# A graph-layer kernel on one core: x loaded in four pieces, the second variance on ScalarE, running maxima in fp16, and the gathers on GpSimd regrouped

## The diff under test

x_pb is loaded in four pieces, each queued ahead of one of the first four chunks, where it was two pieces, the second one behind chunk 0. The credits on which the pair buffers start (pair_done, pair_used) are given at the start of the DVE and PE programs, where they were given after strip 0. The squares and their sum for the second layer norm move from two DVE instructions to four ACT activations with an accumulated output; two small copies that keep maxima move from DVE to ACT. The running maximum of a strip is written in fp16 and turned by a matmul with an fp16 identity. On POOL the windows of gathers are cut by column (14, 14, 14, 14, 4) where they were 12, 16, 16, 12 and 4; the feature store comes ahead of the candidate fetch; and of the last strip's eight fetches half come before the last window and half behind it.

```diff
...
 QUAD = 32
+X_PARTS = ((0, 2), (2, 3), (3, 5), (5, 8))
 FA = D + 2 * HEADS
...
 SPAN = 8192
-WINDOWS = ((11, 0, 3), (12, 3, 7), (13, 7, 11), (14, 11, 14), (15, 14, 15))
+WINDOWS = ((11, 0, 14), (12, 14, 28), (13, 28, 42), (14, 42, 56), (15, 56, 60))
 EARLY = 14 * TB
...
         node = sb("node", [P, NB], I32)
-        runmax = sb("runmax", [P, W])
+        runmax = sb("runmax", [P, W], F16)
+        ident16 = sb("ident16", [P, P], F16)
         top_cls = sb("top_cls", [P, TB, 8])
...
         x_b2_done = sem("x_b2_done")
-        x_in = [sem(f"x_in{k}") for k in range(2)]
+        x_in = [sem(f"x_in{k}") for k in range(len(X_PARTS))]
         x_tq_in = sem("x_tq_in")
...
         x1_done = sem("x1_done")
+        h1_centred = sem("h1_centred")
         var_done = sem("var_done")
...
         cand_done = sem("cand_done")
-        top_kept = sem("top_kept")
+        third_kept = sem("third_kept")
+        lead_kept = sem("lead_kept")
         best_done = sem("best_done")
...
 
-            load_x(0, 0, 2 * CB)
-            sp.dma_start(slot(0), adj_t[0]).then_inc(chunk_in[0], 16)
-            load_x(1, 2 * CB, NB)
-            for n in range(1, RING):
+            for n, (g0, g1) in enumerate(X_PARTS):
+                load_x(n, g0 * CB, g1 * CB)
                 sp.dma_start(slot(n), adj_t[n]).then_inc(chunk_in[n], 16)
...
 
-            def fetch_candidates(s):
-                pool.wait_ge(cls_row_done, s + 1)
-                pool.sem_inc(pool_past, 1)
-                for k in range(TB):
+            def fetch_rows(k0, k1):
+                for k in range(k0, k1):
                     for g in range(CLS):
...
 
+            def fetch_candidates(s):
+                pool.wait_ge(cls_row_done, s + 1)
+                pool.sem_inc(pool_past, 1)
+                fetch_rows(0, TB)
+
             def gather(w, t0, t1):
+
+                pool.wait_ge(best_done, (t1 + TB - 1) // TB)
                 for t in range(t0, t1):
...
                 add_b2(s + 1)
+                store_agg(s - 1)
                 fetch_candidates(s)
-                store_agg(s - 1)
-            for w, (known, s0, s1) in enumerate(WINDOWS):
+            for w, (known, t0, t1) in enumerate(WINDOWS):
                 if known + 1 < S:
                     add_b2(known + 1)
+                if w:
+                    pool.wait_ge(got[w - 1], 16 * (WINDOWS[w - 1][2] - WINDOWS[w - 1][1]))
+                store_agg(known - 1)
                 if known < S - 1:
                     fetch_candidates(known)
-                if w:
-                    pool.wait_ge(got[w - 1], 16 * TB * (WINDOWS[w - 1][2] - WINDOWS[w - 1][1]))
-                store_agg(known - 1)
+                else:
+                    pool.wait_ge(cls_row_done, S)
+                    fetch_rows(0, TB // 2)
                 pool.wait_ge(agg_stored, 16 * known)
-                pool.wait_ge(best_done, s1)
-                gather(w, s0 * TB, s1 * TB)
-            fetch_candidates(S - 1)
-
+                gather(w, t0, t1)
+            fetch_rows(TB // 2, TB)
 
...
                 ).then_inc(late_in, 16)
-            pool.wait_ge(best_done, S)
             gather(len(WINDOWS), LATE, LATE + 2)
...
 
+            def keep_third(s):
+                act.wait_ge(cls_top, s * TB + TB)
+                act.copy(third[:, bass.ds(s * TB, TB)], top_cls[:, :, CLS]).then_inc(third_kept, 1)
+
+            def keep_lead(s):
+                act.wait_ge(cand_top, s * TB + TB)
+                act.copy(lead[:, bass.ds(s * TB, TB), :], top_cand[:, :, 0:2]).then_inc(lead_kept, 1)
+
             def deviation_h1(s):
-                act.wait_ge(var_done, s + 1)
+                act.wait_ge(h1_centred, s + 1)
+                for k in range(TB):
+                    act.activation(tmp[:, k, :], cen[:, k, :], ACT.Square, accum_out=stat[:, 2, k:k + 1]).then_inc(var_done, 1)
+                act.wait_ge(var_done, s * TB + TB)
                 act.activation(stat[:, 3, :], stat[:, 2, :], ACT.Sqrt, bias=eps[:, :], scale=1.0 / D)\
...
                 halve(s, 4)
+                keep_third(s - 1)
+                if behind >= 2:
+                    keep_lead(s - 2)
                 halve(s, 5)
...
             keep_turned(S - 1)
+            keep_lead(S - 2)
+            keep_third(S - 1)
             deviation_h1(S - 1)
...
             keep_features(S - 1)
+            keep_lead(S - 1)
 
...
                 dve.tensor_copy(fold_rows[:, :], pstat[:, 0, 0:1].to_broadcast([P, D])).then_inc(dve_const, 1)
+                dve.tensor_copy(ident16[:, :], ident[:, :]).then_inc(dve_const, 1)
 
...
                 b = slice(g * CB, (g + 1) * CB)
-                dve.wait_ge(x_in[g >= 2], 16)
+                dve.wait_ge(x_in[sum(g >= g1 for _, g1 in X_PARTS)], 16)
                 dve.tensor_reduce(pstat[:, 0, b], x_pb[:, b, :], AX.X, ALU.add).then_inc(pro_chain, 1)
...
 
-            def search_classes(s):
+            def search_classes(s, first=False):
 
...
                 dve.wait_ge(runmax_turned, s + 1)
+                if not first:
+                    dve.wait_ge(third_kept, s)
                 dve.sem_inc(dve_past, 1)
...
                 dve.wait_ge(chain, c0 + 4)
-                dve.tensor_tensor(cen[:, :, :], x1, wide(stat[:, 1, :], TB), ALU.add).then_inc(chain, 1)
-                dve.wait_ge(chain, c0 + 5)
-                dve.tensor_tensor(tmp[:, :, :], cen[:, :, :], cen[:, :, :], ALU.mult).then_inc(chain, 1)
-                dve.wait_ge(chain, c0 + 6)
-                dve.tensor_reduce(stat[:, 2, :], tmp[:, :, :], AX.X, ALU.add).then_inc(var_done, 1)
+                dve.tensor_tensor(cen[:, :, :], x1, wide(stat[:, 1, :], TB), ALU.add).then_inc(h1_centred, 1)
 
...
 
+            dve.sem_inc(pair_done, NPAIR)
             for g in range(NC + 1):
...
             fold_maxima(0)
-            dve.sem_inc(pair_done, NPAIR)
-            strip(1, first=True)
-            with dve.Fori(2, S) as s:
+            strip(1, behind=1)
+            strip(2, behind=2)
+            with dve.Fori(3, S) as s:
                 strip(s)
...
             dve.wait_ge(pool_const, 16)
-            for known, s0, s1 in WINDOWS:
-                dve.tensor_scalar(is_late[:, s0 * TB:s1 * TB], best[:, s0 * TB:s1 * TB], float(known * W), None, ALU.is_ge)\
+            for known, t0, t1 in WINDOWS:
+                dve.tensor_scalar(is_late[:, t0:t1], best[:, t0:t1], float(known * W), None, ALU.is_ge)\
                     .then_inc(late_chain, 1)
...
             for w in range(len(WINDOWS) - 1):
-                dve.wait_ge(got[w], 16 * TB * (WINDOWS[w][2] - WINDOWS[w][1]))
+                dve.wait_ge(got[w], 16 * (WINDOWS[w][2] - WINDOWS[w][1]))
             add_x1(0, EARLY)
...
 
-            dve.wait_ge(top_kept, 2 * S)
+            dve.wait_ge(third_kept, S)
+            dve.wait_ge(lead_kept, S)
             dve.tensor_scalar(gap[:, 0, :], third[:, :], 1.0 + ROUND, None, ALU.mult).then_inc(third_chain, 1)
...
                 for k in range(TB):
-                    last = pe.transpose(ps_turn[:, k * P:(k + 1) * P], runmax[:, k * P:(k + 1) * P], ident[:, :])
+                    last = pe.matmul(ps_turn[:, k * P:(k + 1) * P], runmax[:, k * P:(k + 1) * P], ident16[:, :],
+                                     start=True, stop=True)
                 last.then_inc(runmax_turned, 1)
...
 
+            pe.sem_inc(pair_used, NPAIR)
             pe.wait_ge(pool_const, 3)
...
             last.then_inc(w_ext_ready, 1)
-            pe.wait_ge(dve_const, 6)
+            pe.wait_ge(dve_const, 7)
             pe.wait_ge(w_ext_done, 2)
             mlp_hidden(0)
-            pe.sem_inc(pair_used, NPAIR)
             with pe.Fori(1, S) as s:
...
```

More of the change, by code:

```diff
@@ L744, in search_classes @@
                         .then_inc(cls_done, 1)
-                dve.tensor_copy(third[:, ts], top_cls[:, :, CLS]).then_inc(top_kept, 1)
                 dve.wait_ge(cls_done, s * TB + TB)
@@ L751, in search_classes, with search_candidates @@
                     .then_inc(cls_step_done, 1)
-            def search_candidates(s):
+            def search_candidates(s, first=False):
                 ts = bass.ds(s * TB, TB)
                 dve.wait_ge(cand_in, s * (16 * TB * CLS) + 16 * TB * CLS)
+                if not first:
+                    dve.wait_ge(lead_kept, s)
                 dve.sem_inc(dve_past, 1)
@@ L763, in search_candidates @@
                     dve.max_index(idx_cand[:, k, :], top_cand[:, k, :], cand[:, k, :]).then_inc(cand_done, 1)
-                dve.tensor_copy(lead[:, ts, :], top_cand[:, :, 0:2]).then_inc(top_kept, 1)
                 dve.wait_ge(cand_done, s * TB + TB)
@@ L777, in residual @@
                 x1 = x_tq[:, bass.ds(s * TB, TB), :]
-                c0 = s * 6
+                c0 = s * 4
                 dve.wait_ge(acc_tq_done, s + 1)
@@ L810, in add_bias, with strip @@
                                   bias_row[:, :].unsqueeze(1).to_broadcast([P, TB, D]), ALU.add).then_inc(agg_pre_ready, 1)
```

(8 more changed lines are left out.)

## The computation

```python
# x is 8192x64, adj is 8192x8192, float32
def layer0(X, t, Wt, B, W1, b1, W2, b2):
    h = tanh(concatenate([X, tcol], axis=1) @ W1 + b1)
    XB = X @ B.T
    return h @ W2 + b2 + Wt @ XB - sum(Wt, axis=1, keepdims=True) * XB

def layer1(X, A, W, att_self, att_neigh, bias):      # 8 heads of 8
    feats = (X @ W).reshape(-1, 8, 8)
    scores = leaky_relu(a_self[:, :, None] + a_neigh[:, None, :], 0.2)
    scores = scores + (-1e10 * (1.0 - A))[None, :, :]
    out = einsum('hij,jhd->ihd', softmax(scores), feats) + bias
    return relu(out.reshape(-1, 64))

h = maximum(layernorm(x), 0); x = x + layer0(h, ..., adj, ...)
h = maximum(layernorm(x), 0); x = x + layer1(h, adj, ...)
```

## Where the time went without the edit

| what | value |
|---|---|
| time, median of 3 (range) | 823.39 us (821.93 to 823.69) |
| profiled execution: time / span | 823.35 us / 821.5 us |
| PE busy / DVE busy / ACT busy / POOL busy | 692.8 / 672.2 / 575.0 / 389.2 us |
| DMA over the span | 287.01 MB, mean 349 GB/s |
| ring loads | 128 of 2 MB, median 12.8 us from issue to landing |
| mean granted TensorE clock | 0.937 |

### One profiled run, no edit

How to read it: one execution, slowest core, us unless ns; L and a number is a source line. 1 busy time by engine, 2 the same in 40 slices (tenths; PEclk the granted TensorE clock), 3 DMA queues, 4 the chain that set the end, 5 groups by cost and what they waited for, 6 DMA issues and landing times.

```text
span 821.5 us, 13129 instructions
## 1 busy us (share of the span) xinstructions
PE 692.8 (84%) x4470; PEld 247.3 (30%) x4470; DVE 672.2 (82%) x1007; ACT 575.0 (70%) x347; POOL 389.2 (47%) x281
## 2 busy tenths in 40 slices
PE   4995999999999999999999999999999999781000
PEld 1231333333333333333333333333333323240000
DVE  4583699999999999999999999999999997875120
ACT  3794878687878787878888787879697878551000
POOL 7000270708070616253443425261678587787674
PEclk9997999999999999999999999999999999895555
DMA  8985999999999999999999999999999999721422
GB/s 327 417 325 232 420 409 390 381 427 375 424 379 428 369 427 377 428 376 428 379 428 377 421 380 419 388 411 405 392 424 407 425 379 422 265 107 29 126 34 20
DMA packets 34543, 287.01 MB, mean 349 GB/s; under 512 B 7456, under 2 KB 13968, under 8 KB 18016
## 3 DMA queue, kind: packets, MB, share of 16 engines
q1 hardware_dynamic: 23168, 275.00, 81.1%
q0 software_dynamic: 9056, 9.73, 4.5%
q10 hardware_dynamic: 2304, 2.10, 0.7%
HBM read 279.46 MB, written 7.34 MB: 349 GB/s over the span
## 4 chain that ended last, share of the span: by engine, by line
issue 24%; DVE 23%; POOL 19%; DMA 10%; ACT 4%; PE 2%; DVEq 1%; POOLq 0%; SPq 0%; ACTq 0%
POOL gathered L453 10%; DVE work L718 7%; POOL cand L446 7%; DMA ring<-in_adj_t 6%; DVE work L707 6%; ACT work L538 4%; DMA agg_dram<-agg 3%; DVE work L714 2%; DVE work L724 2%; POOL out L493 1%; PE acc L1008 1%; DVE idx_cls L743 1%; DVE top_cls L739 1%; DVE work L727 1%; DMA work<-agg_dram,late_from 0%
## 5 line engine op out<-in xcount | busy, mean ns | idle before, releaser
L538 ACT CAST work<-ring 128x4096 f16<-128x4096 f32 x128 | 459.2, 3605 | 110.9 <-DVE work L718 56.6
L1008 PE MATMUL acc<-ring,x_pb 128*64 128x512 f32 x2048 | 458.6, 599 | 25.1 <-DMA ring<-in_adj_t 24.8
L446 POOL DMA_INDIRECT cand<-in_adj,cls_row x128 | 229.6, 1794 | 329.0 <-DVE cls_row L748 270.5
L1008 PEld LDWEIGHTS acc<-ring,x_pb 128*64 128x64 f32 x2048 | 140.7, 137 | 331.1 <-issue 277.4
L718 DVE TENSOR_TENSOR work<-work 128x4096 f16<-128x4096 f16 x96 | 219.9, 2291 | 21.7 <-ACT work L538 21.6
L707 DVE TENSOR_TENSOR work<-ring 128x2048 f32<-128x2048 f32 x90 | 211.1, 2359 | 14.6 <-DMA ring<-in_adj_t 13.5
L453 POOL DMA_INDIRECT gathered<-agg_dram,best x64 | 92.0, 1437 | 42.5 <-DMA agg_dram<-agg 24.5
L1026 PE MATMUL row_sums<-work,ones_cols 128*32 128x512 f32 x720 | 91.3, 604 | 5.5 <-DVE work L707 5.5
L1016 PE MATMUL row_sums<-ring,ones_cols 128*32 128x512 f32 x608 | 74.6, 629 | 13.7 <-DMA ring<-in_adj_t 13.7
L433 POOL TENSOR_TENSOR x_tq<-x_tq,b_row 128x256 f32 (+1 forms) x16 | 23.3, 1456 | 42.7 <-DMA x_tq<-in_x 42.4
L759 DVE MAX8 top_cand<-cand 128x8 f32<-128x128 f32 x64 | 13.9, 280 | 34.3 <-DMA cand<-in_adj,cls_row 34.3
(11 more groups left out here) (139 smaller groups left out, 480.8 us busy)
## 6 DMA issues: line engine op xcount, KB each, us to landing
ring<-in_adj_t SPq DMA_DIRECT2D x128, 2048.0 KB, 12.8
agg_dram<-agg POOLq DMA_DIRECT2D x20, 128.0 KB, 7.6
x_tq<-in_x SPq DMA_DIRECT2D x1, 2048.0 KB, 16.2
cand<-in_adj,cls_row POOLq DMA_INDIRECT x128
raw_dram<-feat_stage ACTq DMA_DIRECT2D x16, 128.0 KB, 9.3
out<-gathered SPq DMA_DIRECT2D x1, 1792.0 KB
x_pb<-in_x SPq DMA_DIRECT2D x1, 1536.0 KB, 14.5
gathered<-agg_dram,best POOLq DMA_INDIRECT x64, 6.0
```

The lines of the kernel that those rows point to most:

```text
L446: pool.indirect_dma_start(out=cand[:, k, g * NB:(g + 1) * NB], out_offset=None, in_=classes, in_offset=bass.IndirectOffsetOnAxis(ap=cls_ro ...
L538: act.copy(half_chunk[c % 2], slot(c)).then_inc(half_done, 1)
L1008: last = pe.matmul(acc[0][at:at + D, :], x_pb[:, c * CB + b, :], slot(c)[:, b * W:(b + 1) * W], start=(c == 0 and b < 2), stop=(c == NC - ...
```

## Measured

Run time went down by 3.4%.

The changed kernel takes 795.66 us (median of four, 789.29 to 798.28) beside 823.3 us before: a ratio of 0.9656 with a 95% interval of 0.9597 to 0.9715, or 28 us off. The profiled execution took 796.61 us with a span of 795.0 us.

A forecast was written before the change was run, and what follows sets the result against it. The prediction took the chunk stream to bound the start, nearly full TensorE, VectorE and DMA the loop, and GpSimd the end. Savings of 11 + 6 + 6 = 23 us gave 800 us, range 788 to 812.

The forecast's parts named there:

- Start, forecast 11 us: Start of the kernel: early credit and x in pieces remove TensorE's waits of 8.14 and 2.72 us, about 11 us.
- The pieces of x, 2.7 us of that forecast: Start, strip 0: with x in pieces TensorE's wait of 2.72 us for chunk 1, queued behind x's larger piece, goes.
- Both waits go: Start: the waits for chunk 1 and strip 1's first chunk vanish, later x pieces still landing in time; about 11 us.
- Loop, forecast 6 us (0.4 us a strip): Loop: VectorE loses an estimated 1.4 us a strip; with TensorE and DMA nearly full, 0.4 counted, 6 us over 14 strips.
- End, forecast 6 us: End, bound by GpSimd: storing first and gathering 14 columns instead of 16 in the third window take back 6 us.
- The rival, a slower ScalarE: Loop: ScalarE's added squares and copies release slots later, up to 2.5 us a strip, giving 850 us; chance of slower 0.04.

## Looking back

### Why the prediction was right, and which of its steps was wrong

The forecast of 800 us, 788 to 812, holds the measured 795.66 us. One of its terms was wrong in kind, two were too small and one was too large, and the sum left out that the gains overlap. That it came within 5 us is therefore in part luck.

**The main cause of the outcome is the early credit.** The load of strip 1 waited for a credit on the pair buffers that VectorE gave only after the whole of strip 0, though nothing that it guarded was in use: strip 0 forms no pairs. With the credits alone moved to the start of the programs, the kernel took 810.77 us beside 823.75: 13 us of the 28. Moved back alone in the changed kernel they cost 10.6 us. In the trace the first load of strip 1 is issued at 47.63 us instead of 69.30, and DMA, idle from 60 to 70 us, then runs at 428 GB/s.

**Start, forecast 11 us.** It was put together as 8.14 us of waiting for the first chunk of strip 1 and 2.72 us for chunk 1 of strip 0. The first was right in mechanism and too small: it counted only the first wait. Before the change the ring was empty at the start of strip 1, and its chunks came one by one: the first three could be worked on only from 77.05, 82.0 and 86.8 us. The products of the first three were through at 90.5 us, and at 78.6 us with the credits alone moved to the start. In the changed kernel the filled ring saved 8.3 us at the first product and another 4 us within strip 1: the fold of that strip's maxima began 12.5 us earlier.

**The pieces of x, 2.7 us of that forecast, is the step that failed.** "Both waits go" is true of the wait for chunk 1, but it took the wait for lost time. The first four chunks and x are 10 MB over a DMA that from 18 to 42 us is full with either order (shares of 0.96 to 1.07), and chunk 3 is behind all of it in both. The wait moved to chunk 3 (2.14 us with x in four pieces as the only change), where the kernel before had none. With that change alone the time was 822.29 us beside 823.75, and the ratio's interval of 0.9978 to 1.0006 leaves no room for 2.7 us.

**Loop, forecast 6 us (0.4 us a strip).** The argument was that TensorE and DMA are nearly full, so that 1.4 us less on VectorE would buy little. That held, and the term was somewhat too large: with the squares, sums and copies put back on VectorE and the maxima in fp32 again, the changed kernel took 799.64 us, 4.0 us more, with intervals that overlap. In the traces of before and after, the time from the fold of strip 1's maxima to that of strip 14's, thirteen strips, became 3.4 us shorter (559.54 to 556.14). In 43 us of the loop TensorE is busy 42.09 and DMA has a share of 0.98, with VectorE at 40.03. The Trainium skill, page "DMA: Bandwidth & Descriptors", section "Bandwidth", lists 425 GB/s for a transfer of 16 MB to one core, issued from GpSimd. The trace agrees for these loads of 2 MB issued from SyncE, with 428 GB/s from 60 to 70 us and 409 from 400 to 443 us, so there was little left to gain from the stream.

**End, forecast 6 us.** The mechanism was right and the size too small: with the new order of stores, fetches and gathers on GpSimd as the only change the kernel took 812.32 us beside 823.75, 11.9 us off by the ratio, of which its trace shows 9.2. The term was taken from one wait of GpSimd for a store, 6.39 us, but the kernel before has two more, 7.34 and 7.36 us, ahead of earlier windows of gathers; in their place it now waits for the window before, 3.37 to 5.42 us, and its fetches start earlier. What the term missed is strip 15. It still streams chunks, but VectorE stood there for 7.07 us waiting for the candidates of strip 13, whose fetch was queued behind a window of 16 gathers. With the new order this wait is gone, and strip 15 took 45.0 us instead of 48.75; the stretch behind it fell from 89.8 to 84.3 us, near the forecast's 6.

**The rival, a slower ScalarE, did not come.** It has 1.7 us more work in 43 us (36.63 us for 34.92), about what the two copies and four squares of 0.26 us with their reads should cost. But over the span ScalarE stood idle ahead of its casts for 110.9 us before and for 61.9 after, so the new work fits into waits that it had. With this work moved from VectorE to ScalarE and the maxima in fp16 as the only changes the kernel became faster, 814.92 us.

The gains don't add. Alone the credits give 13.0 us, the pieces of x 0.7, the work taken from VectorE 8 and the order on GpSimd 11.9, 33 to 34 in all, and together they give 28. About 4 us are counted twice, because the last two both shorten the same wait in strip 15: the one brought it from 7.07 to 3.38 us and the other to nothing, and the strip took 44.6 us with the one, 45.0 with the other and 44.5 with both. Some 2 us more are the part of a late start that the loop makes up once VectorE has less work.

### What to carry to other kernels

An idle stretch of DMA at the seam between a prologue and a loop asks what semaphore holds the first load; a credit for a buffer that nobody has used yet can be given at the start, and its worth is the whole empty ring and not only the first wait. A wait for one chunk of a stream that is full is not a loss until the last chunk behind it also comes earlier: reordering equal bytes only moves the wait. On an engine that serves others in order (here GpSimd with fetches and gathers), look for the request that a busier engine waits for and put it ahead of bulk work that nobody waits for yet.

### What the runs showed of the hardware that was not expected

An indirect DMA takes GpSimd 0.95 us, or longer by what VectorE is doing when it starts. In the timeline of the kernel after, both engines:

```profile
685.12 0.95 POOL L460 DMA_INDIRECT gathered<-agg_dram,best  x1 [0.30 <-issue]
685.24 2.29 DVE L732 TENSOR_TENSOR work<-ring 128x2048 f32<-128x2048 f32 x1
686.37 1.99 POOL L460 DMA_INDIRECT gathered<-agg_dram,best  x1 [0.30 <-issue]
687.45 2.28 DVE L743 TENSOR_TENSOR work<-work 128x4096 f16<-128x4096 f16 x1
688.66 1.90 POOL L460 DMA_INDIRECT gathered<-agg_dram,best  x1 [0.30 <-issue]
690.86 0.95 POOL L460 DMA_INDIRECT gathered<-agg_dram,best  x1 [0.30 <-issue]
691.49 2.29 DVE L732 TENSOR_TENSOR work<-ring 128x2048 f32<-128x2048 f32 x1 [1.75 <-DMA ring<-in_adj_t]
```

The gathers at 686.37 and 688.66 us start while VectorE runs an addition or a maximum of two tensors; they take 1.99 and 1.90 us, and each ends 0.83 us behind the end of that instruction. The one at 690.86 us starts in a pause of VectorE and takes 0.95. So does the one at 685.12 us, which started 0.12 us ahead of the addition and ran beside it from then on. In these rows a gather waits for the VectorE instruction that runs when it starts, and one that starts later does not hold it up. In the whole trace 138 of the 143 indirect DMAs that start beside a single TENSOR_TENSOR end 0.75 to 0.95 us behind its end. The Trainium skill, page "GPSIMD Engine Reference", section "1. Specifications", says that GpSimd shares its SBUF interfaces with VectorE and contends with it where a VectorE instruction has two SBUF inputs; the trace agrees, with 1.99 and 1.90 us for 0.95.

GpSimd gains when VectorE has less of this work: with the squares, sums and copies moved to ScalarE and the maxima in fp16 as the only changes it was busy 376.3 us for 389.2, with the same 281 instructions, and with them put back in the changed kernel 396.6 us for 387.1. That this is why the wait in strip 15 became some 4 us shorter is likely, but argued and not isolated by a run.
